# Between the first two gather stages of a graph network: normalising in chunks on ScalarE, and the top rows picked for two blocks in turn

### What does this kernel compute?

```python
x = layernorm(x + L0(x, edges, edge_attr))      # attention with 4 heads, 64 features each
x = layernorm(x + L1(x, W_self, W_neigh, edges))
# L1: h_self = x @ W_self ; h_neigh = x @ W_neigh
#     keep in each row of h_neigh its 32 largest values, zero elsewhere (maxk)
#     return h_self + mean over the incoming edges of the kept rows
x = layernorm(x + L2(x, ...16 relations...))
x = layernorm(x + L3(x, ...two attention layers...))
```

### What was edited?

- The normalising is done chunk by chunk (chunks of 2, 3, 5, 5, 5 and 5 blocks). For each chunk DVE divides, adds, takes stats and means, and computes scale and shift of the chunk before; the final scale and shift of each block (`norm_block`) is on ACT, which writes back to `x_sb`.
- ACT and PE start with transposes and products during the normalising: ACT turns blocks 0 to 4 between chunks, the copy to `xs` is gone (PE transposes `x_sb` itself), and the products have six PSUM banks for five.
- DVE picks the top rows for two blocks in turn: max of one, max of the other, match_replace of one, match_replace of the other. A wait on `d1_top` is now for the instruction before the last. All 25 blocks are written out; the loops of "d1" are gone. Block 24 has no partner.
- The four loads of `w_self` and `w_neigh` are issued before e0. `e0_done` is raised before the normalising. `tab1` has two halves of five blocks, with a semaphore for each. The constants `EPS5` and `EPS6` are set at the start.

The diff, cut to its core:

```diff
-        def norm_dve(dve, s, y, width, eps, link, scratch=big1):
-            for b in range(NB):
-                last = nc.vector.bn_stats(stats[:, b, :], y[:, b, :])
-            link(last)
-            for b in range(NB):
-                last = nc.vector.bn_aggr(mean_var[:, b, :], stats[:, b, :])
-            link(last)
-            nc.vector.tensor_scalar(small[:, 0:NB], mean_var[:, :, 1], eps, None, ALU.add).then_inc(sem("norm_var"), 1)
-            dve.wait_ge(sem("norm_std"), NORMS[s])
-            link(nc.vector.reciprocal(small[:, 96:96 + NB], small[:, 32:32 + NB]))
-            for b in range(NB):
-                last = nc.vector.tensor_scalar(y[:, b, :], y[:, b, :], mean_var[:, b, 0:1], small[:, 96 + b:97 + b],
-                                               ALU.subtract, ALU.mult)
...
+        OUT_BANKS = 6
+        def out_bank(m):
+            return 2 + m % OUT_BANKS
+
+        def first_norm_dve(dve, o0, den, link):
+            for c, (a, b) in enumerate(CHUNKS):
+                part, x_part = o0[:, a:b, :], x3[:, a:b, :]
+                link(nc.vector.tensor_tensor(part.rearrange("p b (a f) -> p b a f", f=F0), part.rearrange("p b (a f) -> p b a f", f=F0),
+                                             bc(den[:, a:b, :].unsqueeze(3), [P, b - a, HEADS, F0]), ALU.mult))
+                link(nc.vector.tensor_tensor(x_part, x_part, part, ALU.add))
+                stats = [stats_block("t0", m, x_of(m)) for m in range(a, b)]
+                if c > 0:
+                    scale_chunk(dve, "t0", c - 1)
+                for m in range(a, b):
+                    mean_block(dve, "t0", m, stats[m - a])
+            scale_chunk(dve, "t0", len(CHUNKS) - 1)
+
+        def top_rows_dve(dve):
+            for i in range(0, NB, 2):
+                pair = range(i, min(i + 2, NB))
+                left, last = {}, {}
+                for m in pair:
+                    after(dve, "d1_out", m + 1)
+                    nc.vector.tensor_tensor(x_of(m), x_of(m), ps[:, out_bank(m), 0:C], ALU.add)
+                    left[m] = ps[:, out_bank(m), C:2 * C]
+                for r in range(MAXK // 8):
+                    work = {m: msg[:, (m % 2 * 2 + r % 2) * C:(m % 2 * 2 + r % 2 + 1) * C] for m in pair}
+                    for m in pair:
+                        after(dve, "d1_top", last.get(m, 0))
+                        dve.nop(nofuse=True)
+                        last[m] = step(nc.vector.max(top8[:, m % 2 * 2 + r % 2, :], left[m]))
+                    for m in pair:
+                        after(dve, "d1_top", last[m])
+                        dve.nop(nofuse=True)
+                        last[m] = step(nc.vector.match_replace(work[m], top8[:, m % 2 * 2 + r % 2, :], left[m], LOWEST))
+                        left[m] = work[m]
+                for m in pair:
+                    after(dve, "d1_top", last[m])
+                    if m // 5 > 1 and m % 5 < 2:
+                        after(dve, f"top_stored{m // 5 % 2}", 16 * (m // 10))
+                    nc.vector.scalar_tensor_tensor(tab1[:, m % 10 * C:(m % 10 + 1) * C], left[m], LOWEST,
+                                                   ps[:, out_bank(m), C:2 * C], ALU.is_equal, ALU.mult).then_inc(sem("block_ev"), 1)
+
+        def top_rows_act(act):
+            def turned(m):
+                after(act, "d1_turned", m + 1)
+                after(act, "d1_out", m - 4)
+                nc.scalar.activation(xts[:, m % 5, :], ps[:, m % 2, 0:C], ACT.Copy).then_inc(sem("d1_xt"), 1)
+            ahead = {1: (0, 1), 2: (2, 3), 3: (4,)}
+            for c, (a, b) in enumerate(CHUNKS):
+                root_chunk(act, "t0", c, EPS5)
+                for m in range(a, b):
+                    norm_block(act, "t0", m, x_of(m), x_of(m))
+                for m in ahead.get(c, ()):
+                    turned(m)
+            for m in range(5, NB):
+                turned(m)
+
+        def top_rows_pe(pe):
+            def turn(m):
+                after(pe, tr("t0", "normed"), per_norm("t0", m + 1))
+                after(pe, "d1_xt", m - 1)
+                for k in range(2):
+                    last = nc.tensor.transpose(ps[:, m % 2, k * P:(k + 1) * P], x_of(m)[:, k * P:(k + 1) * P], ident[:, :])
+                last.then_inc(sem("d1_turned"), 1)
+            def product(m):
+                after(pe, "d1_xt", m + 1)
+                if m >= OUT_BANKS:
+                    after(pe, "block_ev", first["d1"] + m - OUT_BANKS + 1)
+                for k in range(2):
+                    last = nc.tensor.matmul(ps[:, out_bank(m), :], xts[:, m % 5, k * P:(k + 1) * P], wring[:, 0, k, :],
+                                            start=(k == 0), stop=(k == 1))
+                last.then_inc(sem("d1_out"), 1)
+            for m in range(NB + 1):
+                if m < NB:
+                    turn(m)
+                if m > 0:
+                    product(m - 1)
...
             table_store(sp, "d0", table0, 2 * ROW0, tab0, True)
+            for k in range(2):
+                weight(wring[:, 0, k, 0:C], w_self[k * P:(k + 1) * P, :], "w_loaded")
+                weight(wring[:, 0, k, C:2 * C], w_neigh[k * P:(k + 1) * P, :], "w_loaded")
...
                 sp.wait_ge(sem("e0_done"), 1)
-                for k in range(2):
-                    weight(wring[:, 0, k, 0:C], w_self[k * P:(k + 1) * P, :], "w_loaded")
-                    weight(wring[:, 0, k, C:2 * C], w_neigh[k * P:(k + 1) * P, :], "w_loaded")
...
-                table_store(sp, "d1", table1, C, tab1, False)
+                for c in range(NB // 5):
+                    after(sp, "block_ev", first["d1"] + 5 * c + 5)
+                    sp.dma_start(table1[5 * c * P:(5 * c + 5) * P, :].rearrange("(j p) w -> p j w", p=P),
+                                 tab1[:, c % 2 * 5 * C:(c % 2 + 1) * 5 * C].rearrange("p (j w) -> p j w", w=C))\
+                        .then_inc(sem(f"top_stored{c % 2}"), 16)
...
             dve.sem_inc(sem("e0_under"), 1)
+            dve.sem_inc(sem("e0_done"), 1)
...
-            link(nc.vector.tensor_tensor(x3, x3, o0, ALU.add))
-            norm_dve(dve, "n0", x3, C, 1e-5, link, big2)
-            dve.sem_inc(sem("e0_done"), 1)
+            first_norm_dve(dve, o0, den, link)
...
-                blocks(dve, d1)
+                top_rows_dve(dve)
```

More of the change, by code:

```diff
@@ L405, in table_store @@
             blocks(sp, body)
-        TABLE_STORED = {s: 16 * (NB // 5) * (n + 1) for n, s in enumerate(["d0", "d1", "t2", "t3"])}
+        TABLE_STORED = {s: 16 * (NB // 5) * (n + 1) for n, s in enumerate(["d0", "t2", "t3"])}
+        TOP_STORED = [16 * len(range(h, NB // 5, 2)) for h in range(2)]
         W_LOADED = {"d0": 16 * 7, "d1": 16 * (7 + 4), "t2": 16 * (7 + 4 + 2 + 6 + 1 + 3 + 6)}
@@ L795, in gnn_program @@
         STRETCH = {"t2": 0, "t3": 1, "t4": 2}
-        NORMED = {"t1": 0, "t2": 1, "t3": 2, "t4": 3, "t5": 0}
+        NORMED = {"t0": 0, "t1": 1, "t2": 2, "t3": 3, "t4": 4, "t5": 0}
         def tr(s, name):
@@ new lines, in top_rows_dve, with step @@
+        def top_rows_dve(dve):
+            ops = [0]
+            def step(ins):
+                ins.then_inc(sem("d1_top"), 1)
+                ops[0] += 1
+                return ops[0]
+            for i in range(0, NB, 2):
[22 more added lines that the diff above has]
+                                                   ps[:, out_bank(m), C:2 * C], ALU.is_equal, ALU.mult).then_inc(sem("block_ev"), 1)
@@ L833, in moments_in @@
                     store[:, NB * 8:NB * 9], store[:, NB * 9:NB * 10], store[:, NB * 10:NB * 11])
-        MOMENTS = {"t1": moments_in(moments), "t2": moments_in(moments), "t3": moments_in(moments), "t4": moments_in(moments), "t5": moments_in(big1)}
+        MOMENTS = {"t0": moments_in(moments), "t1": moments_in(moments), "t2": moments_in(moments), "t3": moments_in(moments), "t4": moments_in(moments), "t5": moments_in(big1)}
         def stats_block(s, m, src):
@@ L1578, in _ @@
                 pool.iota(to_s, [[P, NSG]], base=TRASH_S, channel_multiplier=1).then_inc(sem("gs_trash"), 1)
-                pool.wait_ge(sem("table_stored"), TABLE_STORED["d1"])
+                for h in range(2):
+                    pool.wait_ge(sem(f"top_stored{h}"), TOP_STORED[h])
                 gather_loop(pool, "e1", table1, C, sd_i, KD, 0, rows_summed(pool, "e1"))
@@ L1617, in _ @@
             nc.scalar.activation(eps0, under, ACT.Exp).then_inc(sem("e0_eps"), 1)
-            norm_act(act, "n0")
             if layers > 1:
-                act.wait_ge(sem("e0_done"), 1)
-                dense_act(act, "d1")
+                top_rows_act(act)
             if layers > 2:
@@ L1648, in _ @@
             dve.wait_ge(sem("consts"), 6)
+            nc.vector.memset(EPS5, 1e-5)
+            nc.vector.memset(EPS6, 1e-6)
             sort_keys(dve, link)
@@ L1738, in _ @@
             o0 = a0[:, :, 0:HEADS * F0]
-            link(nc.vector.tensor_tensor(o0.rearrange("p b (a f) -> p b a f", f=F0), o0.rearrange("p b (a f) -> p b a f", f=F0),
```

(14 more changed lines are left out.)

7 lines of the change are left out of this document (removed).

### What does the profiler show before the change?

One profiled execution on the slowest core, in us unless ns is written; L12 is line 12 of the kernel. 1 busy time (PEld: TensorE's weight loads), 2 busy tenths in 40 slices (PEclk: granted clock), 3 DMA queues, 4 the chain that ended last, 5 costly groups with the idle time before them and its releaser, 6 DMA issues.

```text
span 8945.4 us, 80437 instructions
## 1 busy us (share of the span) xinstructions
PE 5070.2 (57%) x17709; PEld 3398.4 (38%) x17709; DVE 4560.5 (51%) x11322; ACT 1221.8 (14%) x4092; POOL 5223.0 (58%) x5325
## 2 busy tenths in 40 slices
PE   4444444455554159677776655556555556555555
PEld 2333332222232024344444433325555545554554
DVE  5665567666663014444444333335555555555555
ACT  3555552000000000000000000002111112111112
POOL 4666661566666730666666666664666654666664
PEclk7776777677766579788888766667777777677777
DMA  3222221333322025444444333332222223222222
GB/s 83 47 48 47 46 47 30 87 91 90 89 80 62 19 70 166 136 133 134 132 133 112 90 90 90 91 90 75 81 83 83 83 80 76 81 81 82 81 81 68
DMA packets 499429, 753.18 MB, mean 84 GB/s; under 512 B 217891, under 2 KB 351257, under 8 KB 498713
## 3 DMA queue, kind: packets, MB, share of 16 engines
q0 software_dynamic: 236352, 604.00, 24.3%
q1 hardware_dynamic: 262616, 144.15, 5.6%
HBM read 622.95 MB, written 124.79 MB: 84 GB/s over the span
## 4 chain that ended last, share of the span: by engine, by line
PE 30%; another core or an unknown queue 23%; issue 20%; DVE 12%; SPq 8%; POOL 3%; DMA 2%; DVEq 2%; ACT 1%; POOLq 0%; ACTq 0%
PE ps L301 17%; SPq L1429 7%; DVE acc L289 5%; PE ps L2019 4%; PE ps L926 3%; POOL rows L249 3%; PE ps L1319 2%; PE ps L1310 2%; DVE onehot L270 1%; DMA rows<-table2b,slots_s 1%; DVEq L275 1%; DVEq L289 1%; DVE top L519 1%; SPq L1425 1%
## 5 line engine op out<-in xcount | busy, mean ns | idle before, releaser
L289 DVE TENSOR_TENSOR acc<-acc,ps 128x257 f32 (+3 forms) x4992 | 1880.3, 377 | 2656.2 <-remote 1460.7
L301 PE MATMUL ps<-rows,onehot 128*128 128x257 f32 (+1 forms) x4992 | 1845.6, 504 | 1435.6 <-issue 714.6
L249 POOL DMA_INDIRECT rows<-table,slots_d x1664 | 1631.7, 981 | 1050.6 <-issue 485.2
L301 PEld LDWEIGHTS ps<-rows,onehot 128*128 128x128 f32 x4992 | 1069.0, 239 | 2272.3 <-issue 1312.9
L301 PE MATMUL ps<-msg,onehot 128*128 128x136 f32 (+1 forms) x4992 | 1258.1, 414 | 740.1 <-remote 374.1
L301 PEld LDWEIGHTS ps<-msg,onehot 128*128 128x128 f32 x4992 | 1003.8, 259 | 973.5 <-issue 816.1
L249 POOL DMA_INDIRECT rows<-table2f,slots_d x832 | 804.0, 966 | 764.7 <-DMA table2f<-big 326.5
L249 POOL DMA_INDIRECT rows<-table3b,slots_s x832 | 828.0, 995 | 538.6 <-DVE msg L1372 283.2
L249 POOL DMA_INDIRECT rows<-table3a,slots_s x832 | 828.5, 996 | 526.3 <-DVE msg L1372 274.3
L249 POOL DMA_INDIRECT rows<-table2b,slots_s x832 | 798.2, 959 | 437.6 <-issue 225.0
L1319 PE MATMUL ps<-big,msg 128*128 x3328 | 635.4, 351 | 631.3 <-issue 433.6
(11 more groups left out here) (310 smaller groups left out, 4185.7 us busy)
## 6 DMA issues: line engine op xcount, KB each, us to landing
table2f<-big SPq DMA_DIRECT2D x80, 640.0 KB
table2b<-msg SPq DMA_DIRECT2D x200, 256.0 KB
rows<-table,slots_d POOLq DMA_INDIRECT x1664
slots_d<-recs_d SPq DMA_DIRECT2D x832, 2.5 KB
rows<-table2f,slots_d POOLq DMA_INDIRECT x832
rows<-table2b,slots_s POOLq DMA_INDIRECT x832
rows<-table3a,slots_s POOLq DMA_INDIRECT x832
rows<-table3b,slots_s POOLq DMA_INDIRECT x832
```

The costliest lines, as they stand in the source:

```text
L249: nc.gpsimd.indirect_dma_start(out=rows[:, j, 0:width], out_offset=None, in_=table[:, :], in_offset=bass.IndirectOffsetOnAxis(ap=slots[:, ...
L289: nc.vector.tensor_tensor(acc[:, bass.ds(b * width, width)], acc[:, bass.ds(b * width, width)], ps[:, bank + k, 0:width], ALU.add).then_in ...
L301: nc.tensor.matmul(ps[:, bank + k, 0:width], onehot[:, h, k, :], rhs, start=True, stop=True).then_inc(sem(of(s, "tile_sum")), 1)
```

### How long did it take before?

| what | us |
|---|---|
| median of 3 runs without profile | 7343.73 (7342.86 to 7353.45) |
| span of the profiled execution | 8945.4 |
| PE busy | 5070.2 |
| DVE busy | 4560.5 |
| ACT busy | 1221.8 |
| POOL busy | 5223.0 |

### What did the forecast say?

The prediction took the latency of a dependent chain on DVE as the top rows' bound. Gains of 13 us (normalising) and 39 us (top rows), others 0, sum to 52 us: 7343.73 - 52 = 7292 us, range 7277 to 7320.

### Did it help?

Change in run time: -0.56%.

| kernel | median, us | runs | ratio to the kernel before, 95% interval |
|---|---|---|---|
| before | 7349.98 | 5 | |
| changed | 7308.09 | 5 | 0.9944 [0.9932, 0.9955] |

The changed kernel is faster by 42 us in this first comparison, where 52 were forecast. In two later series it was faster by 50 and 51 us by the medians, and by 46 and 51 by the ratios. The stated range (7277 to 7320) holds all three medians, 7308, 7298 and 7302. The forecast's own, narrower range (7284 to 7299) holds only the 7298; 7308 and 7302 lie in the range that was given to rival B (7301 to 7319).

The account below looks back on a forecast made before the run.

Parts of the forecast that it names:

- rival B: Whole change: gain real but smaller, from top rows gaining 21 us, a late last product and scaling; 25 to 43 us, chance 0.14.
- The bound: Top rows on DVE: latency of a dependent chain, about 0.11 us idle behind each instruction, not DVE's work; 5.24 us a block.
- The normalising: DVE before the top rows, with scalings moved to ACT: 28.4 us for 41.6, a gain of 13 us.
- The loads: Four weight loads on SP ahead of e0: under 2 us of issue, covered by records and sort, cost nothing.
- The top rows: DVE, two blocks in turn: 3.62 us a block, 92.1 us for 131.1, a gain of 39 us.
- the low bound: Top rows: only the idle 0.11 us behind each dependent instruction saved, without the overlap; a gain of 21 us.
- PE behind it: PE's products for the top rows: ready before DVE wants them, since PE's pauses get shorter; cost 0.
- From the span to the time: Profiled span to unprofiled time: the stretch's 52 us taken over whole, 7343.73 - 52 = 7292 us.
- The factor of 0.82: Profiled span to time: if the stretch shrank like the whole span, the gain would be 43 us, giving 7301.
- A: Top rows: DVE drains anyway, so taking turns brings nothing and only the normalising gains; 13 us, 7331, chance 0.05.
- C: Whole change: more than forecast, waits cost more without a profile or later stages fit better; over 60 us, chance 0.06.
- D: Top rows: straight code pauses at each of 15 added blocks, 87 us lost, 35 slower net, 7379; chance 0.03.

Follow-up runs that it names:

- e1_single: The changed kernel, but with the top rows picked one block at a time instead of two in turn: 7333.95 us, ratio 0.9986 to the kernel before.
- e5_all: The changed kernel without add and fourth match_replace on DVE, ACT copying out both bank halves, last square root earlier on ACT: 7274.76 us, ratio 0.9894 to the kernel before.
- e6_turns: The changed kernel with the old normalising on DVE, keeping the top rows in turn, early loads and six banks: 7310.57 us, ratio 0.9937 to the kernel before.
- e2_late_loads: The changed kernel with the four weight loads back behind `e0_done`, itself raised before the normalising: 7299.48 us, ratio 0.9942 to the kernel before.
- a0_before: The kernel before, unaltered, run against itself for a trace with a span near its time: 7349.43 us, ratio 1.0006.

### Why was the prediction right, step by step?

**The bound.** Named rightly: a chain of instructions on DVE in which each waits for the one before. e1_single shows it by the order alone, 36.6 us.

**The normalising, 28.4 us forecast, 29.85 measured** (1240.94 to 1270.79). The sum was close with two errors against each other. The wait for the last root was put at 0.5 us from the earlier trace rows, where ACT stands idle when the root is asked for; here it is busy with the scalings of chunk 4, and 2.5 us pass. That ACT's 2.6 us were "hidden" was true of the scalings and wrong of what queues behind them. The other way, the 0.6 us for the chunks' means were too many. e5_all, with the root one instruction later than the first scaling, has 0.5. The term's gain was 13 and is 11.8; e1_single, with 14 us on the clock and 15.7 in the stretch, and e6_turns, 8.3 short of the changed kernel, bracket it. They don't agree to the last microsecond since the first also has the end of the loops and the second keeps part of the gain in its shorter wait for the first product.

**The loads, 0.** Right: with the loads behind `e0_done` (e2_late_loads) the stretch is 127.0 us as well.

**The top rows, 92.1 us forecast, 91.1 measured.** A pair takes 7.11 us, not 7.24, because the load of the values takes 0.06 in the new order for 0.08. The price of 0.33 us came from stage e1, where the same instructions stood with other work between them, and it was the right one; the low bound (21 us) was far off. In this case's traces an instruction starts 0.33 us behind one of 0.41 that it doesn't wait for, and 0.53 behind one whose result it waits for. By the rule of the Trainium skill (VectorE: DVE Perf Modes, The DRAIN you can't avoid), as the prediction gave it, e1_single would have been as fast as the changed kernel; it is 36.6 us slower in the stretch. The same section of that page adds that an instruction that isn't held starts earlier, which the prediction left out; the trace agrees with this addition, by the 0.33 us.

**PE behind it, 0.** Right, no product was late. The granted clock rose from 0.76 to 0.83, and full slow products (3.4 to 3.8 us) begin only behind pauses. The reason given, that the pauses get shorter, is only half true: PE's waits for DVE fell from 38.5 us in all to 22.2, but the longest is still 3.2 us where it was 3.3.

**The sum.** 52 us forecast, 52.2 between the same two instructions of a0_before and the changed kernel's three traces. That it fits so closely is in part luck: the normalising gave 11.8 for 13 and the top rows 40.0 for 39, so that two errors of about 1 us cancel. The whole time shows the sum as 42, 50 and 51 us.

**From the span to the time.** Taking it over whole fits two of the three comparisons; in the first, 10 us are missing, and the later stages' 7 to 9 us above leave open whether all of that is scatter. The factor of 0.82 had no ground: the long span came from elsewhere, the stretch is 178.9 us in the long trace and 179.3 in the short one.

**The rivals.** A is shown wrong by e1_single. B is wrong in its reasons, though 42 us lay within its 25 to 43: its low bound (21 us) is refuted by the 40.0 measured, no product came late, and the factor of 0.82 had no ground. The stretch had its whole 52 us in the trace of that comparison too. C, no sign. D: the straight code has no gap with an unknown releaser; the one pause in 91 us for which DVE waited for nothing visible is 0.2 (the row "DVE msg L848 <- issue").

Open is why the first column of the table varies between 1218 and 1240 us. It holds the sort and e0, which nothing here changes, and no run was made for it.

### What carries over to other kernels?

Where an engine waits for its own last result after every instruction, a second independent item of work taken in turn is worth the difference of two numbers that a trace has already: start to start with the wait, and start to start of independent ones. Here these are 0.53 and 0.33 us, and times 8 waits times 24 blocks this estimates 38 us, for 36.6 measured. Two in turn were enough here, because a result that is ready 0.53 us after its instruction's start is wanted only 0.66 after it, behind two starts; three added nothing. The runs price the wait for the end of the instruction before. Whether a dependent instruction without a wait would start earlier, and be right, was not run.

And when work moves to an engine that was idle, look at what else the first engine will ask of it: the scalings were free, but a square root of 0.3 us queued behind them came 2 us late.

### What did the runs show that was not expected?

A trace 22% longer than the kernel's time was exact in the stretch that mattered: 178.9 us against 179.3 in a trace of the right length. In that stretch POOL stands idle until the last store has landed, and DVE sets the pace. The long trace had its excess in all three other pieces, 173, 507 and 913 us, and its mean granted clock was 0.730 where a0_before has 0.811; what caused the excess is open.

Cutting several traces at the same instructions priced the change better than the whole times did. The stretch repeated within 0.1 us in the three traces of the changed kernel and within 0.4 in the two of the kernel before, while the whole time of one kernel ranged over 36 us in 23 runs (7326.6 to 7362.67).
